# Moving the second batch's value projections behind the first scores, and reordering statistics, exponents and normalisation in two scans

## The edit

In the attention, both value projections of the second batch (`v0`, `v1`) stand behind the first scores instead of v0 in front of them and v1 behind; they use banks 4 and 5 instead of 1 and 2. The evaluation of the queries' sign (`qm`) stands ahead of the second set's keys instead of between them. In the first scan, `stats`, `rstd`, `xhat`, `front`, `dt` and the first convolutions and taps stand one or two places later. Between the scans, the decay tables (`cum`) stand ahead of the finish of the first scan's last two blocks (`yg`), and `G` ahead of its first transposes (`yT`). In the second scan, `rstd`, `xhat`, `front` and the first two tiles of the last feed-forward's first batch stand later. No operation is added or left out.

```diff
@@ -99,11 +99,11 @@
 
     out += tail(0, m0=4) + [("clear",), ("resid", 0), ("stats", 2)] + tail(1, 1, 0, 4) + tail(1, m0=4) + [("xhat", 2), ("front", 2)]
     out += [("resid", 1), ("stats", 3)] + proj(0, "k") + [("xhat", 3)] + keys(0, 0, 1, 2, 3) + proj(0, "v0", "v1") + [("front", 3)]
-    out += [("turn", 0)] + proj(0, "q0", "q1") + [("qt", 0), ("perm", 0)] + proj(1, "k") + [("cast", 0, 0), ("hots", 0)] + proj(1, "v0")
-    out += [("lay", 0), ("cast", 0, 1)] + keys(1, 0, 1) + [("qm", 0)] + keys(1, 2, 3)
+    out += [("turn", 0)] + proj(0, "q0", "q1") + [("qt", 0), ("perm", 0)] + proj(1, "k") + [("cast", 0, 0), ("hots", 0), ("lay", 0), ("cast", 0, 1), ("qm", 0)]
+    out += keys(1, 0, 1, 2, 3)
 
     steps = {
-        (0, 0): proj(1, "v1") + [("gather", 0, 0), ("gather", 0, 1), ("turn", 1), ("cast", 1, 0), ("hots", 1), ("lay", 1)]
+        (0, 0): proj(1, "v0", "v1") + [("gather", 0, 0), ("gather", 0, 1), ("turn", 1), ("cast", 1, 0), ("hots", 1), ("lay", 1)]
                 + proj(1, "q0") + [("cast", 1, 1), ("values", 0)],
         (0, 1): [("perm", 1)] + proj(1, "q1") + [("qt", 1)] + keys(2, 0, 1) + [("qm", 1)],
         (0, 2): [("gather", 1, 0)] + keys(2, 2, 3) + [("turn", 2), ("hots", 2)],
@@ -181,20 +181,20 @@
         out += [("xt", 0, t), ("rows", 0, t)]
     out += [("coef", 0)] + tail(7, 0) + tail(7, 1, 0, 2)
     out += rounds(0, {
-        (0, 0): tail(7, 1, 2, 4), (0, 2): tail(7, 1, 4, 6), (1, 0): tail(7, 1, 6, 8), (1, 1): [("resid", 7)], (2, 0): [("stats", 9)],
-        (2, 1): [("rstd", 9)], (3, 0): [("xhat", 9, 0)], (3, 1): [("xhat", 9, 1)], (4, 0): [("front", 9)], (4, 1): [("dt", 1)],
-        (5, 0): conv(1, 0), (5, 1): conv(1, 1) + log(1, 0), (6, 0): taps(1, 0, 1, 2), (6, 1): taps(1, 0, 3),
-        (7, 3): conv(1, 2), (7, 2): conv(1, 3), (7, 1): silu(1, 0) + taps(1, 1, 1), (8, 0): log(1, 1), (8, 1): taps(1, 1, 2, 3),
+        (0, 0): tail(7, 1, 2, 4), (0, 2): tail(7, 1, 4, 6), (1, 0): tail(7, 1, 6, 8), (1, 1): [("resid", 7)], (2, 1): [("stats", 9)],
+        (3, 1): [("rstd", 9)], (4, 0): [("xhat", 9, 0)], (4, 1): [("xhat", 9, 1)], (5, 0): [("front", 9)], (5, 1): [("dt", 1)],
+        (6, 0): conv(1, 0), (6, 1): conv(1, 1) + log(1, 0), (7, 3): taps(1, 0, 1, 2), (7, 2): taps(1, 0, 3) + conv(1, 2),
+        (7, 0): conv(1, 3), (7, 1): silu(1, 0) + taps(1, 1, 1), (8, 0): log(1, 1), (8, 1): taps(1, 1, 2, 3),
         (9, 0): log(1, 2) + silu(1, 1), (9, 1): taps(1, 2, 1, 2) + conv(1, 4), (10, 0): log(1, 3), (10, 1): taps(1, 2, 3) + silu(1, 2) + conv(1, 5),
         (11, 0): taps(1, 3, 1, 2), (11, 1): log(1, 4), (12, 0): taps(1, 3, 3) + taps(1, 4, 1) + silu(1, 3), (12, 1): taps(1, 4, 2, 3),
         (13, 0): taps(1, 5, 1, 2), (13, 1): taps(1, 5, 3) + silu(1, 4, 5),
     })
-    out += [("yg", 0, 2), ("yg", 0, 3)] + each("cum", 1, CUMS) + [("xt", 1, 0), ("xt", 1, 1), ("yT", 0, 0), ("yT", 0, 1), ("G", 1)]
+    out += each("cum", 1, CUMS) + [("yg", 0, 2), ("yg", 0, 3), ("xt", 1, 0), ("xt", 1, 1), ("G", 1), ("yT", 0, 0), ("yT", 0, 1)]
     out += [("yT", 0, 2), ("yT", 0, 3), ("xt", 1, 2), ("xt", 1, 3)] + each("rows", 1, T) + [("coef", 1)]
     out += rounds(1, {
         (0, 0): tail(8, 0, 0, 2), (0, 2): tail(8, 0, 2, 4), (0, 1): [("rr", 0)], (1, 0): tail(8, 1, 0, 2), (1, 1): tail(8, 1, 2, 4) + [("resid", 8)],
         (2, 0): [("z", 1, 0)], (2, 1): [("z", 1, 1), ("stats", 10)], (3, 0): [("z", 1, 2)], (3, 1): [("z", 1, 3)],
-        (4, 0): [("xhat", 10, 0)], (4, 1): [("rstd", 10), ("xhat", 10, 1)], (5, 1): [("front", 10)], (6, 1): units(10, 0, 1), (7, 2): units(10, 1, 2),
+        (4, 1): [("rstd", 10)], (5, 0): [("xhat", 10, 0)], (5, 1): [("xhat", 10, 1)], (6, 0): [("front", 10)], (7, 3): units(10, 0, 1), (7, 2): units(10, 1, 2),
         (8, 1): units(10, 2, 3), (9, 1): units(10, 3, 4), (11, 0): units(10, 4, 5), (12, 1): units(10, 5, 6),
     })
     out += [("yg", 1, 2), ("yg", 1, 3), ("rr", 1)] + units(10, 6, 7) + each("yT", 1, T) + units(10, 7) + tail(9)
@@ -300,7 +300,7 @@
             if m0 == 0:
                 use({1: 6, 2: 6, 7: 0, 8: 0, 10: 2}.get(p, 4) + j, "tail", p, j)
         elif kind == "proj":
-            use(PROJ.index(at[1]) % 4, at[1], at[0])
+            use({"v0": 4, "v1": 5}[at[1]] if at[0] and at[1][0] == "v" else PROJ.index(at[1]) % 4, at[1], at[0])
         elif kind == "qt":
             use(4, "qt", at[0])
         elif kind == "qm":
```

## The program it belongs to

```python
x = x + 0.5 * _L0_ffn_ref(_layernorm(x), ...)   # weights looked up in a table of 16
x = x + _L0_attn_ref(_layernorm(x), Wq, Wk, Wv, Wo)
x = x + 0.5 * _L0_ffn_ref(_layernorm(x), ...)
x = x + 0.5 * _L1_ffn_ref(_layernorm(x), ...)   # Hadamard transforms, 1024 inner
x = x + _L1_attn_ref(_layernorm(x), ...)        # a chunked scan
x = x + 0.5 * _L1_ffn_ref(_layernorm(x), ...)
```

```python
k_idx = jnp.argsort(keys, axis=-1)
v_sorted = jnp.take_along_axis(v, k_idx[..., None], axis=2)
attn_top = jax.nn.softmax(q[..., None] * top_keys[:, :, None, :], axis=-1)
out_top = jnp.einsum('bhsk,bhkd->bhsd', attn_top, top_vals)
out = q_pos * out_top + (1.0 - q_pos) * out_bot
```

```python
dt = jax.nn.softplus(dt_raw + dt_bias)
y = _chunked_scan(xh, dt, A, B, C) + xh * D[:, None]
yg = y.reshape(b, l, D_INNER) * silu(z)
yn = yg * jax.lax.rsqrt(jnp.mean(yg * yg, axis=-1, keepdims=True) + EPS) * norm_weight
return yn @ out_proj_w.T
```

## The kernel as it stood

| | before |
|---|---|
| time, median of 3 runs | 628.75 us (627.47 to 630.29) |
| profiled execution, time and span | 630.41 us, span 628.6 us |
| TensorE matmul busy | 560.6 us (89%) |
| VectorE busy | 393.1 us (63%) |
| ScalarE busy | 211.6 us (34%) |
| GpSimd busy | 187.7 us (30%) |
| chain that ended last | TensorE 65%, VectorE 21%, ScalarE 6%, issue 5%, GpSimd 2%, DMA 1% |
| mean granted TensorE clock | 0.94 |

### One profiled run, no edit

How to read it: one execution, slowest core, us unless ns; L and a number is a source line. 1 busy time by engine, 2 the same in 40 slices (tenths; PEclk the granted TensorE clock), 3 DMA queues, 4 the chain that set the end, 5 groups by cost and what they waited for, 6 DMA issues and landing times.

```text
span 628.6 us, 7000 instructions
## 1 busy us (share of the span) xinstructions
PE 560.6 (89%) x2476; PEld 360.8 (57%) x2476; DVE 393.1 (63%) x715; ACT 211.6 (34%) x365; POOL 187.7 (30%) x177
## 2 busy tenths in 40 slices
PE   0789899969999988999999999968776997999997
PEld 0334347526573545777788857734224644578886
DVE  7978995898894583254651494455896667453220
ACT  0332120666555467212470356301225411221220
POOL 1100004033126223308531073536350754710000
PEclk9999999977875699999999999998987998999999
DMA  8600100000000000000200000000000000000000
GB/s 321 218 0 0 51 1 1 1 18 18 1 18 18 1 2 1 0 2 1 88 0 1 2 1 1 0 0 1 1 0 1 1 2 0 2 0 1 33 2 33
DMA packets 7106, 13.18 MB, mean 21 GB/s; under 512 B 2032, under 2 KB 5152, under 8 KB 6560
## 3 DMA queue, kind: packets, MB, share of 16 engines
q1 hardware_dynamic: 4480, 7.43, 3.6%
q10 hardware_dynamic: 2592, 5.30, 2.3%
HBM read 10.64 MB, written 1.05 MB: 19 GB/s over the span
## 4 chain that ended last, share of the span: by engine, by line
PE 65%; DVE 21%; ACT 6%; issue 5%; POOL 2%; DMA 1%; DVEq 0%; SPq 0%; POOLq 0%; ACTq 0%
PE bank L1560 21%; PE bank L1652 19%; PE bank L1769 5%; PE bank L1710 2%; DVE U L1116 2%; PE bank L1728 2%; PE bank L1516 2%; PE bank L1598 2%; PE bank L1577 2%; PE bank L1505 2%; DVE U L1123 2%; DVE U L1446 1%; PE bank L1669 1%; DVE XH L1156 1%; PE bank L1610 1%
## 5 line engine op out<-in xcount | busy, mean ns | idle before, releaser
L780 POOL TENSOR_TENSOR U<-HT,U 128x512 f32<-128x512 f32 x54 | 59.4, 1121 | 78.3 <-DVE HT L1466 35.1
L1769 PE MATMUL bank<-U 128*128 128x512 f32 x96 | 49.9, 628 | 12.8 <-DVE bank L1379 4.9
L1652 PE MATMUL bank<-WDN,HT 128*128 128x256 f32 x256 | 56.6, 379 | 0.0
L1560 PE MATMUL bank<-XTH,WUGH 128*128 128x512 f32 x128 | 55.5, 434 | 0.0
L1311 DVE SCALAR_TENSOR_TENSOR HT<-bank,WSUG,SG 128x512 f32<-128x512 f32 x32 | 23.9, 749 | 48.4 <-PE bank L1560 39.7
L1652 PEld LDWEIGHTS bank<-WDN,HT 128*128 128x128 f32 x256 | 48.5, 190 | 7.9 <-issue 1.4
L1379 DVE TENSOR_TENSOR bank<-bank,U 128x512 f32<-128x512 f32 x54 | 37.6, 697 | 24.4 <-PE bank L1769 20.8
L1560 PE MATMUL bank<-XTL,WUGH 128*128 128x512 f32 x128 | 50.4, 394 | 0.0
L1560 PE MATMUL bank<-XTH,WUGL 128*128 128x512 f32 x128 | 50.3, 393 | 0.0
L1560 PE MATMUL bank<-XT,WGHOST 128*128 128x512 f32 (+1 forms) x96 | 43.0, 596 | 4.6 <-DVE WGHOST L1128 2.1
L794 POOL TENSOR_TENSOR RSTD<-VEPS,NHALF 128x4 f32<-128x4 f32 x12 | 14.0, 1165 | 110.2 <-DVE VEPS L1145 110.2
(11 more groups left out here) (210 smaller groups left out, 1110.8 us busy)
## 6 DMA issues: line engine op xcount, KB each, us to landing
U<-in_w_ug ACTq DMA_DIRECT2D x2, 1024.0 KB, 11.5
U<-in_w_in SPq DMA_DIRECT2D x1, 1344.0 KB, 5.7
U<-in_gu_idx SPq DMA_DIRECT2D x1, 1120.0 KB, 8.7
X<-in_x SPq DMA_DIRECT2D x2, 512.0 KB, 10.7
WDN<-in_w_dn ACTq DMA_DIRECT2D x2, 512.0 KB, 14.2
U<-HT SPq DMA_DIRECT2D x16, 64.0 KB, 2.0
CST<-in_cst ACTq DMA_DIRECT2D x1, 892.0 KB, 11.2
U<-in_down_idx SPq DMA_DIRECT2D x1, 640.0 KB, 19.6
```

The source lines that it names most:

```text
L780: nc.gpsimd.tensor_tensor(W[n % WBUFS].rearrange("p (h c) -> p h c", c=HP), xd, ft.unsqueeze(2).to_broadcast([P, NH, HP]), ALU.mult).then_ ...
L1560: ins = nc.tensor.matmul(dst[0:rows, :], w, xt, start=(t == 0), stop=(t == len(terms) - 1))
L1652: ins = nc.tensor.matmul(dst[:, i * D:(i + 1) * D], lhs(2 * j + i), rhs, start=(m == 0 and i == 0), stop=(m == last and i == 1), skip_grou ...
L1769: done(nc.tensor.matmul(dst[:, :], GM4[:, t, lv, :], W[n % WBUFS] if lv else XDT[b][:, t, :], start=(t == 0 and lv == LEVELS - 1), stop=Tr ...
```

## On the chip

The edit hardly moved the run time (-0.46%).

| | before | after |
|---|---|---|
| time, median of 20 runs | 630.11 us (625.53 to 631.48) | 625.38 us (623.22 to 630.45) |
| ratio of the times, with its interval | | 0.9954 (0.9933 to 0.9975) |
| profiled execution, time and span | 630.41 us, span 628.6 us | 623.22 us, span 621.4 us |
| TensorE matmul busy | 560.6 us (89%) | 556.5 us (90%) |
| chain that ended last, VectorE's share | 21% | 25% |

The change makes the kernel faster by 0.46%, about 2.9 us. That is less than half of the 7.1 us that were forecast (628.75 to 621.6). The medians differ by 4.7 us, the means by 2.8 us (629.2 and 626.4). The two profiled executions differ by 7.2 us, but single executions of either kernel spread over some 6 to 7 us, and the profile after is the fastest of its 20. So the ratio counts, and the two traces show only where time can move.

A forecast was written before the change was run, and what follows sets the result against it. TensorE is busy 89% of the span but waits on other engines' order where the change acts, so waits were priced: 2.5 + 1.5 + 2.8 + 0.5 = 7.3 us of 628.75, stated as 621.6 us, range 616.5 to 627.5.

The forecast's parts named there:

- the largest term: Between the scans: exponents first and the group mask ahead of the transposes, 2.8 us faster.
- Attention: Second batch's attention: gather may start some 5 us sooner, value picking moves up only by part; 2.5 us faster.
- The sum: Whole kernel: the terms 2.5 + 1.5 + 2.8 + 0.5 us added to 7.3 us faster.
- First scan: First scan: later statistics take most of the 5.95 and 4.82 us waits away, later rounds crowd; 1.5 us faster.
- Between the scans: Step into the second scan: exponents begin near 479 us, TensorE's 3.60 us wait shrinks; 2.8 us faster.
- Second scan: Second scan: later normalisation removes the 2.93 us VectorE wait, first feed-forward tile a round later; 0.5 us faster.
- The rival that was named: Both scans: rounds left unfilled open new TensorE waits, the clock falls, 632 us; slower had chance 0.09.

## Looking back

### Why the prediction was wrong in its size

**The outcome.** The whole change measured 0.9954 of the time before (0.9933 to 0.9975), about 2.9 us, and its main cause is one line: the second scan's decay tables ahead of the first scan's finish (the same line puts the masked products ahead of the first transposes). With that line alone the kernel took 624.53 us against 628.44, ratio 0.9911 (0.9882 to 0.994). The forecast was 7.1 us faster, and it had given a change of under 0.5% a chance of 0.17. (Its terms add up to 7.3 us, which would be 621.45 and not 621.6.) The direction was right, and the largest term was seen; the term of the attention was wrong, and it is the one that cost the forecast its size.

**Attention, forecast 2.5 us faster: this step failed.** The prediction said that the gather of the values may start some 5 us sooner, and it did, by 4.72 us (137.46 instead of 142.18 us). It went on that the picking of the values on VectorE would move up only by part, and gave the whole step 2.5 us. With the attention's part alone the kernel measured 1.0001 (0.9981 to 1.0021). In the trace the copies that end the value picking began 2.0 us sooner (148.42 instead of 150.43 us), the weighing of the values 1.81 us, and the sign of the second batch's queries 0.16 us, which is less than the 0.25 us by which that execution was ahead before any moved step. Two things stand in the way:

- The earlier gather lets GpSimd split the next set's values sooner, and its instruction now falls on VectorE's eight small copies. One of these copies took 2.08 us, where the median of the eight is 178 ns. The first line below is from the view of that source line after the change, for these eight copies (minimum, median and maximum in ns); the second is the slow copy in the timeline, the third the GpSimd instruction that ran meanwhile:

```profile
L1286 DVE COPY U<-U x8: 171/178/2085, 148.4 to 151.7; 32x32 f32<-32x32 f32 x8
```

```profile
149.57 2.08 DVE L1286 COPY U<-U 32x32 f32<-32x32 f32 x1
149.49 2.13 POOL L731 TENSOR_TENSOR U<-HT,U 128x1024 bf16<-128x1024 f32 x1 [2.65 <-ACT U L1005]
```

  Before the change only the first copy met a GpSimd instruction, near its end, and took 1.24 us: the eight took 2.60 us instead of 3.42, and TensorE, which came later, had no wait for them. The Trainium skill, in "SBUF — State Buffer", section "Who interferes with whom", says that a VectorE copy in a two-port mode and a GpSimd instruction exclude each other for a whole instruction. The trace agrees: the copy that began 0.08 us behind the GpSimd instruction ended within 0.05 us of its end. In which mode the copy ran no view shows.

- TensorE, which now gets to the weighing early, waits 2.16 us for those copies, and then runs at a lower granted clock: 0.66 on average from 152 to 157 us, against 0.94 before. The weighing took 1.73 us instead of 1.06 and the projection behind it 2.73 us instead of 1.96. From the start of the weighing to the transposes behind that projection it was 4.68 us instead of 3.04, which is 1.6 of the 1.81 us. That the wait makes the clock fall is not shown: the two came together in six traces of six, but no run removes the wait and keeps the rest of the order.

**The sum, taken as additive: by the times this failed too.** Beside the scans' part the attention's part does not give zero but takes back: on one chip the scans' part alone measured 0.9916 (0.9887 to 0.9945) and the whole change 0.997 (0.9938 to 1.0002), with intervals that just touch. The earlier pair, on different chips, was 0.992 against 0.9954, and of 44 executions of the whole change 18 took more than 626.5 us, of 14 with the scans' part alone none. This is shown by the times alone. In the traces the feed-forward tile behind the attention starts only 0.2 us later on average with the part, and none caught an execution of the whole change at 630 us, so what loses these 3 us is open. That later stretches of low clock fall differently when the work ahead of them moves is a guess.

**First scan, forecast 1.5 us faster: not settled.** GpSimd's wait for the variance fell from 5.95 to 4.55 us and TensorE's from 4.82 to 3.03 us, and the first scan took 70.35 us on average of seven traces with the later statistics and 71.62 us of four without. That is 1.3 us, under the spread of 2.7 us within the seven. The forecast had said that later statistics take most of these waits away; they took 1.40 and 1.79 us, and a new wait of 0.95 us for VectorE came ahead of them (at 420.00 us). With this part alone the kernel measured 0.9995 (0.9967 to 1.0024), which holds both 1.5 us and nothing.

**Between the scans, forecast 2.8 us faster: right by the rows, less than the time shows.** The exponents start 3.3 us behind the first scan's last multiplication instead of 6.2 us, which is 2.9 us, since the table load no longer waits for the squares. To the first scan's residual step the gain is 2.1 to 3.5 us, more where the wait of 3.60 us was followed by a low clock. By its time, 0.9911, the line is worth 3.8 to 7.4 us; what exceeds 3.5 us of that no row of that stretch shows.

**Second scan, forecast 0.5 us faster: too small to see.** Without this part the change measured 0.9969 (0.9948 to 0.999), with it 0.9963 (0.9942 to 0.9984). The prediction had said that the later norm takes the 2.93 us wait on VectorE out. It did not: the wait, again of 2.93 us, moved from a level's product to the transposes of the norm.

**The rival that was named, 632 us from new waits in the rounds of the scans, did not come.** The scans' parts together gained 5.0 us (0.992, and 0.9916 again), close to the forecast's 4.8 us for them. That is luck in part: the line between the scans alone measured 5.6 us against a forecast of 2.8, and the other two terms did not stand out of the spread. The large new wait came in the attention, where none had been expected.

### What to carry to other kernels

When a step is moved ahead on one engine, follow what its earlier end sets free on the others: here an earlier gather put a GpSimd instruction onto VectorE's copies, and TensorE came early only to wait 2.16 us and go on at 0.66 of its clock. An earlier start is worth only what the next common wait leaves of it, so read that wait's other inputs before you count the gain. Where single executions spread by 1%, time each part alone and the parts together on the same chip: two profiles (7.2 us apart here) do not tell the difference of the medians (4.7 us) or of the ratio (2.9 us).

### What the runs showed of the hardware that was not expected

- A short matmul queue behind a wait of 2.1 to 2.25 us ran at a granted clock of 0.50 to 0.70 in six traces of six; without that wait, and in another order of the work ahead, it had 0.90 to 1.00 in five of five.
- TensorE can be busy by the profile for 8 us and be granted half clock all that time, in the scores, the weighing and the gather of the attention. This is the stretch from 194 to 202 us, first in the kernel before and then in the second profiled execution of the whole change, which was as busy with the same kinds of work and had the full clock:

```profile
194.00:202.00 8.00, 8.00 (x71) 4.23 (x66) 2.69 (x4) 3.93 (x7) 6.32 (x6) 0.50 0.09 21
```

```profile
194.00:202.00 8.00, 8.00 (x100) 5.25 (x100) 1.95 (x3) 5.58 (x11) 7.08 (x6) 1.00 0.04 11
```

- The same order of work took 69.65 to 72.33 us in the first scan, with stretches of low clock in different places from one execution to the next. The Trainium skill, in "TensorE: Matmul & The Clock Gate", section "What's actually happening", says that the clock is gated by the engine's recent activity and that how many matmuls run slowly varies from run to run. The traces agree with the second; of the first they show that the busy time of the profile does not tell the clock (8.00 of 8.00 us busy at 0.50 and at 1.00).
- One 32x32 copy on VectorE took 2.08 us beside a GpSimd instruction of 2.13 us, against a median of 178 ns. Another such copy, in the next set of eight at 173 us, took 2.13 us in the kernel before as well as after.
